# Attention and quantised feed-forward on one core: a later maximum pass and another order of the last pair

### What does this kernel compute?

```python
def ref(x, Wq, Wk, Wv, Wo, bo, tw, fbias, act_scale):      # x: (1, 2048, 128) float32
    n = layernorm(x)
    q, k, v = n @ Wq, n @ Wk, n @ Wv                       # 16 heads of 64
    logits = q @ k.T / 8 ; logits += causal mask
    x = x + softmax(logits) @ v @ Wo + bo
    n = layernorm(x)
    scale = max(act_scale, 1e-5)
    n = nan_to_num(clip(round(n / scale), -127, 127) * scale, nan=0, posinf=1e4, neginf=-1e4)
    return x + n @ (tw - 1).T + fbias
```

### What was edited?

- AHEAD goes from 44 to 38, and the opening no longer does items 54 to 59 but leaves them to the steps.
- The first pair keeps a table of its own. In the others k 0 is at step 5 (was 9), k 1 at 9 (was 13), q 1 at 13 (was 17), k 2 at 17 (was 21), q 2 at 19 (was 25), k 3 at 25 (was 23); the v jobs go later, shift 3 goes from step 19 to 21, shift 1 of the next pair from 32 to 34.
- In the last pair the turning of the quantised block and the last product write to the two banks of the maximum pass in place of misc, and come later (steps 27 to 43 in place of 21 to 38 for blocks 0 to 2). The work of DVE for them is cut into measure, normalise, round and clip, each at a step of its own, and blocks 0 and 1 share one square root.
- The output of the last pair does its four products of yT with the identity ahead of the wait for the scaled values; that of block 3 goes to the bank o_ps.
- The memset of quant goes from ahead of the square root to clip.

```diff
-AHEAD = 44
+AHEAD = 38
 ...
+FIRST_EVENTS = {
+    6: ("sum", 0, 0), 8: ("shift", 0, 2), 9: ("k", 1, 0), 10: ("v", 1, 0), 11: ("q", 1, 0), 12: ("out", 0, 0),
+    13: ("k", 1, 1), 14: ("sum", 0, 1), 16: ("v", 1, 1), 17: ("q", 1, 1), 18: ("out", 0, 1), 19: ("k", 1, 2), 20: ("v", 1, 2),
+    21: ("shift", 0, 3), 22: ("v", 1, 3), 24: ("v", 1, 4), 25: ("q", 1, 2), 26: ("sum", 0, 2), 28: ("v", 1, 5),
+    29: ("k", 1, 3), 30: ("out", 0, 2), 31: ("shift", 1, 0), 33: ("q", 1, 3), 34: ("shift", 1, 1),
+}
+
+
 EVENTS = {
-    1: ("v", 0, 6), 2: ("sum", -1, 3), 4: ("out", -1, 3), 5: ("v", 0, 7), 6: ("sum", 0, 0), 8: ("shift", 0, 2),
-    9: ("k", 1, 0), 10: ("v", 1, 0), 11: ("q", 1, 0), 12: ("out", 0, 0), 13: ("k", 1, 1), 14: ("sum", 0, 1),
-    16: ("v", 1, 1), 17: ("q", 1, 1), 18: ("out", 0, 1), 19: ("shift", 0, 3), 20: ("v", 1, 2), 21: ("k", 1, 2),
-    22: ("v", 1, 3), 23: ("k", 1, 3), 24: ("v", 1, 4), 25: ("q", 1, 2), 26: ("sum", 0, 2), 28: ("v", 1, 5),
-    29: ("q", 1, 3), 30: ("out", 0, 2), 31: ("shift", 1, 0), 32: ("shift", 1, 1),
+    1: ("v", 0, 6), 2: ("sum", -1, 3), 4: ("out", -1, 3), 5: ("k", 1, 0), 6: ("sum", 0, 0), 8: ("shift", 0, 2),
+    9: ("k", 1, 1), 10: ("v", 0, 7), 11: ("q", 1, 0), 12: ("out", 0, 0), 13: ("q", 1, 1), 14: ("sum", 0, 1),
+    16: ("v", 1, 0), 17: ("k", 1, 2), 18: ("out", 0, 1), 19: ("q", 1, 2), 20: ("v", 1, 1), 21: ("shift", 0, 3),
+    22: ("v", 1, 2), 24: ("v", 1, 3), 25: ("k", 1, 3), 26: ("sum", 0, 2), 28: ("v", 1, 4),
+    29: ("q", 1, 3), 30: ("out", 0, 2), 31: ("shift", 1, 0), 32: ("v", 1, 5), 34: ("shift", 1, 1),
 }
 
 
 LAST_EVENTS = {
-    21: ("qturn", 0, 0), 22: ("prod", 0, 0), 25: ("qturn", 0, 1), 27: ("prod", 0, 1), 37: ("qturn", 0, 2),
-    38: ("prod", 0, 2), 49: ("qturn", 0, 3), 50: ("prod", 0, 3),
+    27: ("qturn", 0, 0), 28: ("prod", 0, 0), 31: ("qturn", 0, 1), 33: ("prod", 0, 1), 39: ("qturn", 0, 2),
+    43: ("prod", 0, 2), 49: ("qturn", 0, 3), 50: ("prod", 0, 3),
+}
+
+
+LAST_ROOTS = {21: (0, 1), 33: (2,), 45: (3,)}
+LAST_WORK = {
+    18: ("measure", 0), 20: ("measure", 1), 23: ("normalise", 0), 24: ("normalise", 1), 25: ("round", 0),
+    26: ("clip", 0), 28: ("round", 1), 29: ("clip", 1), 32: ("measure", 2), 35: ("normalise", 2),
+    36: ("round", 2), 37: ("clip", 2), 45: ("measure", 3), 46: ("normalise", 3), 47: ("round", 3), 48: ("clip", 3),
 }
 ...
-    ("items", 48, 54), ("end", "sum", 0), ("unit", 7), ("items", 54, 60),
+    ("items", 48, 50), ("unit", 7), ("items", 50, 52), ("end", "sum", 0), ("items", 52, 54),
 ...
     now, u = at_step(pair, s)
-    if u in EVENTS:
-        kind, rel, arg = EVENTS[u]
+    table = FIRST_EVENTS if now.is_first else EVENTS
+    if u in table:
+        kind, rel, arg = table[u]
 
 ...
-                if got:
+                if got and got[0][0] not in ("qturn", "prod"):
 ...
+        def last_bank(kind, arg):
+
+            if kind == "out":
+                return o_ps if arg == BLOCKS - 1 else misc
+            return max_ps[("qturn", "prod").index(kind)]
 
 ...
+                if kind in ("qturn", "prod"):
+
+                    pe.wait_ge(max_taken, PAIRS * ITEMS)
+                    wait(pe, drained[kind], arg or None)
+                    if kind == "prod":
+                        pe.wait_ge(drained["qturn"], arg + 1)
+                elif before and not (kind == "out" and pair.is_last and arg == BLOCKS - 1):
 ...
                     pe.wait_ge(drained["out"], BLOCKS * (PAIRS - 2) + arg + 1)
+                    to = last_bank(kind, arg)
+                    if arg == BLOCKS - 1:
+                        pe.wait_ge(o_copied, BLOCKS * PAIRS)
                     for r in range(PER_BLOCK):
                         at = slice(P * r, P * (r + 1))
-                        pe.matmul(misc[:, at], yT[:, BLOCK * arg:BLOCK * (arg + 1)][:, at], ident[:, :],
-                                  start=True, stop=False, skip_group_check=True)
-                        if r == 0:
-                            pe.wait_ge(o_scaled, BLOCKS * (PAIRS - 1) + arg + 1)
-                            if arg == 0:
-                                wait(pe, wo_in[pair.parity], wo_loads(pair))
-                        mm = pe.matmul(misc[:, at], o_norm[:, at], wo_sb[pair.parity][:, :], start=False, stop=True,
+                        pe.matmul(to[:, at], yT[:, BLOCK * arg:BLOCK * (arg + 1)][:, at], ident[:, :],
+                                  start=(r == 0), stop=False, skip_group_check=True)
+                    pe.wait_ge(o_scaled, BLOCKS * (PAIRS - 1) + arg + 1)
+                    if arg == 0:
+                        wait(pe, wo_in[pair.parity], wo_loads(pair))
+                    for r in range(PER_BLOCK):
+                        at = slice(P * r, P * (r + 1))
+                        mm = pe.matmul(to[:, at], o_norm[:, at], wo_sb[pair.parity][:, :], start=False, stop=True,
                                        skip_group_check=True)
 ...
-                    for kind, of, arg in events_at(pair, s - 2):
-                        if kind == "out" and of.is_last:
-                            take_root(slice(PER_BLOCK * arg, PER_BLOCK * (arg + 1)), 2 + arg + 1)
+                    if s in LAST_ROOTS:
+                        bs = LAST_ROOTS[s]
+                        take_root(slice(PER_BLOCK * bs[0], PER_BLOCK * (bs[-1] + 1)), 2 + bs[-1] + 1)
 ...
-                dve.wait_ge(var_done, n)
                 dve.wait_ge(root_done, n)
 ...
+            def measure_again(b):
                 dve.wait_ge(drained["out"], BLOCKS * (PAIRS - 1) + b + 1)
-                measure(ts)
+                measure(block_tiles(b))
 
             def normalise_again(b):
+                roots = [bs for t, bs in sorted(LAST_ROOTS.items())]
+                for n, bs in enumerate(roots):
+                    if bs[0] == b:
+                        invert_roots(range(PER_BLOCK * b, PER_BLOCK * (bs[-1] + 1)), 2 + n + 1)
+                link(normalise(dve, block_tiles(b)))
+
+            def round_off(b):
                 ts = block_tiles(b)
+
+                xq = xn[:, ts.start:ts.stop, :].rearrange("p t d -> p (t d)")
+                link(dve.tensor_scalar(xq, xq, per_scale[:, :], ROUND, ALU.mult, ALU.add))
+
+                dve.tensor_scalar(unclipped[:, :], xq, ROUND, scale_used[:, :], ALU.subtract, ALU.mult)
+                link(dve.tensor_scalar(clipped[:, :], xq, ROUND, QB, ALU.subtract, ALU.min))
+
+            def clip(b):
+                ts = block_tiles(b)
+                number = unclipped[:, :].bitcast(I32)
                 dve.wait_ge(filled["qturn"], b) if b else None
                 dve.memset(quant[:, :], 0.0)
-                invert_roots(ts, 2 + b + 1)
-                link(normalise(dve, ts))
-
-            def quantise(b):
-                ts = block_tiles(b)
-
-                xq = xn[:, ts.start:ts.stop, :].rearrange("p t d -> p (t d)")
-                link(dve.tensor_scalar(xq, xq, per_scale[:, :], ROUND, ALU.mult, ALU.add))
-
-                dve.tensor_scalar(unclipped[:, :], xq, ROUND, scale_used[:, :], ALU.subtract, ALU.mult)
-                link(dve.tensor_scalar(clipped[:, :], xq, ROUND, QB, ALU.subtract, ALU.min))
-                number = unclipped[:, :].bitcast(I32)
                 dve.tensor_tensor(number, unclipped[:, :], unclipped[:, :], ALU.is_equal)
                 link(dve.tensor_scalar(clipped[:, :], clipped[:, :], -QB, scale_used[:, :], ALU.max, ALU.mult))
 
 ...
-                    for kind, of, arg in events_at(pair, s - 3):
-                        if kind == "out" and of.is_last:
-                            normalise_again(arg)
-                    for kind, of, arg in events_at(pair, s - 4):
-                        if kind == "out" and of.is_last:
-                            quantise(arg)
+                    work, b = LAST_WORK.get(s, (None, None))
+                    if work == "measure":
+                        measure_again(b)
+                    elif work == "normalise":
+                        normalise_again(b)
+                    elif work == "round":
+                        round_off(b)
+                    elif work == "clip":
+                        clip(b)
```

More of the change, by code:

```diff
@@ L533, in event @@
             def event(kind, pair, arg, before):
-                if before:
+                if kind in ("qturn", "prod"):
[4 more added lines that the diff above has]
+                elif before and not (kind == "out" and pair.is_last and arg == BLOCKS - 1):
                     event_gone(pe, *before)
@@ L572, in event @@
                     for r in range(PER_BLOCK):
-                        mm = pe.transpose(misc[:, P * r:P * (r + 1)], quant[:, P * r:P * (r + 1)], ident[:, :])
+                        mm = pe.transpose(last_bank(kind, arg)[:, P * r:P * (r + 1)], quant[:, P * r:P * (r + 1)], ident[:, :])
                     mm.then_inc(filled[kind], 1)
@@ L577, in event @@
                     for r in range(PER_BLOCK):
```

(24 more changed lines are left out.)

### What does the profiler show before the change?

The page is one execution under the profiler, slowest core; times in us unless marked ns, Lnnn a source line. Parts: engine busy times, 40 slices in busy tenths (PEclk is TensorE's granted clock), DMA queues, the critical chain, the costliest instruction groups (busy, mean ns, idle before and its releaser), DMA issues.

```text
span 922.4 us, 12849 instructions
## 1 busy us (share of the span) xinstructions
PE 853.6 (93%) x3929; PEld 503.8 (55%) x3929; DVE 752.3 (82%) x1769; ACT 413.4 (45%) x605; POOL 500.8 (54%) x476
## 2 busy tenths in 40 slices
PE   4798999999999999999999999999999999988873
PEld 3554555566555555566555555566555555545432
DVE  7677988788987988788987988788987988779484
ACT  3533444455444444455444444455444444445241
POOL 6654537654566537654566537654566445654350
PEclk9998999999999999999999999999999999999895
DMA  3110120111011120111011120111010120100000
GB/s 95 30 29 26 24 80 1 23 44 35 1 24 26 24 80 2 24 44 35 2 24 26 24 80 2 24 45 35 1 24 16 24 81 1 24 13 1 24 6 17
DMA packets 20227, 26.24 MB, mean 28 GB/s; under 512 B 3264, under 2 KB 11456, under 8 KB 19648
## 3 DMA queue, kind: packets, MB, share of 16 engines
q1 hardware_dynamic: 20160, 25.44, 10.8%
HBM read 3.28 MB, written 1.05 MB: 5 GB/s over the span
## 4 chain that ended last, share of the span: by engine, by line
PE 65%; DVE 19%; issue 8%; ACT 4%; POOL 3%; DMA 0%; POOLq 0%; DVEq 0%; ACTq 0%
PE o_ps L631 19%; PE max L594 13%; PE st L613 10%; PE st L610 10%; DVE part_max L847 5%; PE misc L568 3%; POOL acc L1112 3%; ACT probs L738 2%; PE misc L547 2%; DVE acc L874 1%; DVE ky_1a L799 1%; DVE recip L822 1%; PE misc L515 1%; DVE junk L853 1%; DVE misc L830 1%
## 5 line engine op out<-in xcount | busy, mean ns | idle before, releaser
L1112 POOL TENSOR_TENSOR acc<-acc,probs 128x512 f32<-128x512 f32 (+5 forms) x256 | 339.5, 1326 | 215.2 <-ACT probs L738 200.4
L738 ACT ACTIVATE probs<-st 128x1024 f32<-128x1024 f32 (+1 forms) x320 | 280.7, 896 | 383.9 <-PE st L613 381.9
L847 DVE TENSOR_REDUCE part_max<-max 128x1 f32<-128x512 f32 x383 | 253.6, 683 | 51.9 <-PE max L594 47.6
L631 PE MATMUL o_ps<-probs,v 128*64 128x512 f32 (+3 forms) x1280 | 272.8, 545 | 1.4 <-POOL probs L1087 1.0
L878 DVE TENSOR_TENSOR acc<-acc,probs 128x512 f32<-128x512 f32 (+1 forms) x192 | 154.8, 806 | 6.4 <-ACT probs L738 4.6
L631 PEld LDWEIGHTS o_ps<-probs,v 128*64 128x64 f32 x1280 | 77.3, 137 | 130.5 <-issue 92.2
L1108 POOL TENSOR_TENSOR acc<-probs 128x512 f32<-128x512 f32 (+2 forms) x32 | 54.6, 1705 | 104.5 <-ACT probs L738 104.5
L1087 POOL TENSOR_SCALAR_AFFINE_SELECT probs<-probs 128x256 f32<-128x256 f32 x128 | 60.8, 475 | 67.0 <-ACT probs L738 66.5
L852 DVE TENSOR_REDUCE part_max<-max 128x1 f32<-128x384 f32 (+1 forms) x187 | 76.3, 408 | 6.5 <-PE max L594 6.1
L853 DVE CUSTOM_DVE_ANT_0 junk<-max,mask_qk 128x128 f32<-128x128 f32 x251 | 70.3, 280 | 5.5 <-PE max L594 4.5
L610 PE MATMUL st<-qx_1a,kx_1a 128*128 128x512 f32 (+2 forms) x160 | 61.6, 385 | 0.0
(11 more groups left out here) (184 smaller groups left out, 1359.9 us busy)
## 6 DMA issues: line engine op xcount, KB each, us to landing
v<-xn SPq DMA_DIRECT2D x4, 1024.0 KB, 5.3
kx_0a<-kx_0a SPq DMA_DIRECT2D x16, 128.0 KB, 2.2
kx_0b<-kx_0b SPq DMA_DIRECT2D x16, 128.0 KB, 2.3
kx_1a<-kx_1a SPq DMA_DIRECT2D x16, 128.0 KB, 2.2
kx_1b<-kx_1b SPq DMA_DIRECT2D x16, 128.0 KB, 2.3
x_sb<-in_L_attn_x SPq DMA_DIRECT2D x4, 256.0 KB, 3.6
qy_0a<-qx_0a SPq DMA_DIRECT2D x8, 128.0 KB
qy_0b<-qx_0b SPq DMA_DIRECT2D x8, 128.0 KB
```

The costliest lines, as they stand in the source:

```text
L631: mm = pe.matmul(o_ps[HEAD * h:HEAD * (h + 1), c0:BLOCK], v_sb[pair.parity][:, j, HEAD * h:HEAD * (h + 1)], probs[u % RING][:, h, c0:BLOCK ...
L738: act.activation(probs[u % RING][:, :, c0:BLOCK], st_ps[u % 2][:, :, c0:BLOCK], ACT.Exp, scale=SCALE).then_inc(probs_done, 1)
L847: dve.tensor_reduce(part_max[:, b, row, ch:ch + 1], logits[:, :], AX.X, ALU.max).then_inc(max_taken, 1)
L1112: pool.tensor_tensor(to[:, :, c0:BLOCK], to[:, :, c0:BLOCK], probs[u % RING][:, heads, c0:BLOCK], ALU.add).then_inc(acc_pool, 1)
```

### What were the times without the change?

| what | value |
|---|---|
| time, median of 3 runs | 926.01 us (925.64 to 926.38) |
| the profiled execution: time, span | 924.15 us, 922.4 us |
| busy over the span: PE, DVE, POOL, ACT | 93%, 82%, 54%, 45% |
| reduction of one 128 x 512 item (DVE, L847) | 683 ns, 383 of them |
| granted clock, mean of the run | 0.976 |

### What happened to the run time?

The edit saved 1.4% of the run time.

The changed kernel takes 912.69 us (median of 4 runs, 911.62 to 913.87) against 925.83 us (923.78 to 926.38) of the kernel before on the same chip: ratio 0.9862, 95% interval 0.9842 to 0.9882, so 1.4% faster. The profiled execution has a span of 911.4 us (922.4 before) at a granted clock of 0.981 (0.976).

The account below looks back on a forecast made before the run. PE, nearly full in the middle of the run, was taken to set the time. Gains of 3 + 7 + 2 + 0.5 + 2 = 14.5 us, less 2 us taken back, gave 913.5 us, between 905 and 921 us 8 times in 10.

Parts of the forecast that it names:

- The waits of the turnings should mostly go: Last pair: two non-final waits of the turnings (4.6 and 2.6 us) and 3.6 us of L594 mostly go, 7 us gained.
- the turnings' two inner waits: Last pair: PE's two waits at L573 other than the final one, 4.6 and 2.6 us, expected mostly to go.
- the items' 3.6 us: Last pair: PE's 3.6 us of waits at L594, expected mostly to go as part of the 7 us.
- 7 + 2 us: Last pair: 7 us from waits that mostly go, plus 2 us from less of the lowered clock.
- Since VectorE works in pieces: Last pair: DVE working in pieces was one reason given for the 7 us of waits that should mostly go.
- The clock: Last pair: with the holes goes some of the lowered clock (0.91), half of 10% of 60 us, counted as 2 us.
- The opening: Start of the run: six items fewer, 4.1 us of DVE; about 3 us of PE work returns in last-pair holes; 3 us gained.
- The middle: Middle pairs: one k or q job of DVE leaves the full stretch, 0.3 us per pair, 2 us in all.
- The end: After the final wait: four products fewer save 0.9 us, the memset of quant takes some back, 0.5 us counted.
- The way to the other side: Block 3's later maxima and scores: PE waits 3.5 us in each of 7 pairs, kernel about 943.5 us; slower: 0.05.

### Why was the prediction right, and where its reasons were not?

The time forecast, 913.5 us with a range of 905 to 921 us, holds: 912.69 us were measured, 1.4% less than the 925.8 us of before. The reasons hold only in part.

**The main cause.** The gain is that of the last pair's new order. With the maximum pass left 44 items ahead and only that order changed, the kernel took 915.3 us against 925.0 us of before: 9.7 us, of the 13.1 us that the whole change brought. From the last pair's first sum to the end the profile fell from 121.2 to 113.3 us: PE stood still for 4.1 us less (30.6 and 26.5 us), and was busy for 3.7 us less (90.6 and 86.8 us) at about the same number of instructions (418 and 427). Three things in that order are shown to matter. The normalisation must not lie between items of the maximum pass: with the pass 38 ahead and the old order, PE waited 8.6 us for reductions, 5.0 of them behind the quantisation and 3.2 behind the normalisation (before the change 3.6 us in all), one block took 46.8 us in place of 38.0, and the kernel took 928.2 us; with the normalisation moved behind the pass it took 923.7 us. The turnings must have PSUM banks of their own: with them back in the shared bank the changed kernel took 920.3 us, since one of them waited 7.6 us, about 4 for its values and then 3.5 for the division of a block's sums, and PE stood still for 5.7 us more in all. And the steps of VectorE's work and of the turnings have to fit each other: with the normalisation moved behind the pass and banks of their own for the turnings, but the work still in its old form and the turnings right behind it, the kernel still took 925.2 us. From the last pair's first sum to the end that kernel took 12.2 us more than the changed one: PE stood still for 6.6 us more (4.7 of them in the waits for quantised values, 23.3 us against 18.6) and was busy for 5.6 us more at the same number of instructions (424 and 427), at a granted clock of 0.91 in place of 1.00 in one stretch. Which of the later turnings, exact steps and the other form of the output's products makes which part was not separated.

**"The waits of the turnings should mostly go": the step that failed.** The prediction counted 7 us for the turnings' two inner waits (4.6 and 2.6 us) and the items' 3.6 us, because the work comes in pieces and later. PE's waits for quantised values grew instead, from 12.9 to 18.6 us in total, of which the final one is 8.3 and 8.7 us; the inner ones are 9.9 us in place of 4.6. The turning's 2.6 us (until VectorE had taken the product of the block before from the shared bank) and the items' 3.6 us did go. So did two waits that were not counted: 1.9 us of a product for the division, and 2.0 of the 2.6 us that the final output's products waited for the scaled values. The stretches of the last pair from its first sum to its fourth fell by 5.8 us (99.2 to 93.4), where 7 + 2 us were counted, and half of the fall is PE's busy time (3.0 us).

**"Since VectorE works in pieces": not shown.** With each block's normalisation, rounding and clipping behind each other in one step the kernel took 912.6 us, the same as the changed one; the intervals leave room for about 2 us either way. PE's waits for quantised values were even shorter then (11.0 us in place of 18.6), and other waits took their place. So the total of those waits alone doesn't tell the time.

**The clock.** 2 us were counted, as half of 10% of 60 us, which is 3 us. In the stretch of the last pair that ends with its third sum the granted clock went from 0.91 to 1.00 and PE's busy time fell by 1.9 us at nearly the same number of instructions (140 and 138); in the next it fell from 0.92 to 0.87. These are means over a stretch between two levels, 0.50 and 1.00 of full speed, 1.2 and 2.4 GHz: in the kernel before, windows of 2 us right behind standstills of PE of 3.2, 2.6, 1.9 and 4.7 us show 0.50 to 0.55; in the changed kernel those behind standstills of 4.2 and 5.7 us show 0.50, and behind one of 2.2 us it stayed at 1.00. Other executions of nearly the same code had it fall elsewhere (the same stretch shows 0.92 to 1.00 in five kernels with the new order), so this term is likely real but can't be sized to 1 us here. That there are these two levels is also what the Trainium skill says (TensorE: Matmul & The Clock Gate, Part 1: The HAM clock gate). One of the output's products took 0.43 us at 0.50 in the trace before and 0.29 us at 1.00 after, and four transposes of the quantised block took 1.1 us at 0.50 and 0.6 us at 1.00.

**The opening, counted at 3 us.** It gained 4.7 us: from the first sum to the second the time fell from 27.9 to 23.2 us. In the six experiments with the pass 38 ahead it was 23.2 us but once (24.8), in the two with 44 ahead 27.0 and 27.8 us. The prediction set the six reductions at 683 ns each, 4.1 us; up to the second sum VectorE was busy for 3.3 us less, with six instructions fewer. The rest came with PE's own busy time, which fell from 24.6 to 21.1 us with three instructions fewer, at a granted clock of 1.00 in place of 0.88. But the items do come back: with the new order in place the later pass is worth only 2.6 us of time (915.3 to 912.7 us), and with the old order it costs 3 us.

**The middle, counted at 2 us gained.** It lost 1.2 us (694.6 to 695.7 us from the second sum to the seventh pair's last). The earlier k and q jobs are worth about 1.3 us there (from the first pair's last sum: 625.3 us with their old steps, 624.0 us with the new, 623.1 us before), which only covers a part of what the later pass costs; the times don't show it (911.4 us with the old steps).

**The end, counted at 0.5 us.** It gained 2.05 us. The term was mis-sized: from the scaling to the addition the output took 3.9 us before and 1.2 us after, not 0.9 us less. Two instructions in the row were taken for two products, but here one such product shows as two, so four products are 1.7 us; and PE did the rest at a granted clock of 1.00 in place of 0.50. Alone this part brought 923.2 us, 0.9973 of before, with 19.3 us behind the last sum. The changed kernel gives 0.56 us of it back (19.9 us): the memset, which ran beside ACT's square root before, now stands in the chain with 0.48 us and a gap of 0.17 us ahead of it.

**The way to the other side** was that scores of block 3 wait for the shift in each of 7 pairs, 3.5 us each. It happens in one pair, the last, for 2.1 us; its rows in the changed kernel (the turning, the copy, the second DMA's issue, the scores):

```profile
835.48 0.27 PE L572 MATMUL misc<-ident,row_max 128*8 128x128 f32 x1
...
838.01 0.25 ACT L752 ACTIVATE shift<-misc 8x128 fp32r<-8x128 f32 x1
...
838.96 0.63 SPq L478 DMA_DIRECT2D qy_1b<-shift  x1
...
840.71 0.47 PE L643 MATMUL st<-qx_1a,kx_1a 128*128 128x512 f32 x1 [2.15 <-DMA qy_1b<-shift]
```

ACT copies the maxima 2.3 us after PE has turned them, since it first does an exponential, the load of the square root's table and the root; the other pairs have no such load. The three kernels with the pass 38 ahead in which the roots stand elsewhere show no wait for the shift either, so the new place of the root is what makes it.

### What carries over to other kernels?

When an engine gets a second kind of work at the end of a kernel, look at what stands in line behind each piece on that engine and on each shared buffer: here a wait of 5.0 us came from quantisation between two reductions, and 3.5 us more from a turning in line behind a division for one PSUM bank. A wait is put down to the one that came last: look when the others were done before all of it is counted for that one. Measure parts of a change together as well as alone: the later maximum pass cost 3 us with the old order and gave 2.6 us with the new one, and the banks were worth 7.6 us in one place and nothing in another. A float32 product of 128 x 128 x 128 shows as two instructions here, a transpose as one: check what one product costs before a row is turned into a saving.

### What did the runs show of the hardware?

- A load of ACT's function table took 1283 ns each time (L727 and L738 before, L761 and L772 after), and the next ACTIVATE that waited for nothing else started 0.02 us behind it. The Trainium skill (ScalarE: Activation LUTs, What ACT_TABLE_LOAD costs) gives the same 1283 ns and a drain of about 1380 ns beside it; these rows agree with the load and show no drain. Two blocks that share one square root need fewer loads: seven in place of nine, and ACT was busy for 2.7 us less in the whole run (413.4 and 410.7 us). What that is worth in time was not separated. The 1 us gained in the stretch to the last pair's second sum (21.0 to 21.2 us in the five kernels with a root there, 20.0 to 20.1 us in the five without) comes with the root and the measuring of block 0 having left that stretch.
- PE waited 7.6 us for a bank at which VectorE's reads and writes were still to come, the last 3.5 us of them for the bank alone. The Trainium skill (PSUM — Partial Sum Buffer, Summary: rules for kernel authors) tells authors to aim matmuls at another bank than the one being read. Here banks of their own paid in the changed order (912.7 against 920.3 us) and not in the order where the data itself comes late (925.2 us with them, 923.7 us without).
- Means of the granted clock in the same stretch of the same work differ between executions: from the start to the first sum 0.93 to 1.00 at 69.1 to 66.4 us with the pass 38 ahead, so a single profile carries up to 2.7 us of it.
